# Splitting the projections between ScalarE, VectorE and GpSimd, and moving layer 2's weight preparation into layer 1

## The diff under test

In the attention, `rc` is no longer made where there is no rotary step: ACT makes the high part straight from PSUM (with the bias where there is one), VectorE subtracts it from PSUM, and the bank is free only after that. The remainder stands behind the first head's maxima of its slice instead of ahead of them. The low part is made by GpSimd. In the causal layers the three blocks of 128 columns are reduced in one operation and the last two maxima are joined eight heads at a time. Layer 2's factors are loaded with the other weights, and multiplied at the start of layer 1; GpSimd scales the experts' weights in layer 1, two experts a turn; the clearing of rows stands in the route stage.

```diff
-        proj_act = Steps(sem("proj_act"), "rows cols" if bias else "both")
         proj_pe = Steps(sem("proj_pe"), "rows cols" if rope else "both")
         rope_dve = Steps(sem("rope_dve"), "rows cols")
         rope_pool = Steps(sem("rope_pool"), "rows cols")
         split_act = Steps(sem("split_act"), "high middle")
-        split_dve = Steps(sem("split_dve"), "rest low")
+        split_dve = Steps(sem("split_dve"), "rest")
+        split_pool = Steps(sem("split_pool"), "low")
...
-            jobs += [("xnT", 2, xnT_act, "xnT"), ("proj", 2, proj_act, proj_act.names[-1])]
+            jobs += [("xnT", 2, xnT_act, "xnT"), ("proj", 2, split_dve, "rest")]
...
-                for part, made, step in ((0, split_act, "high"), (1, split_act, "middle"), (2, split_dve, "low")):
+                for part, made, step in ((0, split_act, "high"), (1, split_act, "middle"), (2, split_pool, "low")):
...
-                    if s == turn_new + 1 and new is not None and not rope:
-                        if causal:
-                            act.wait_ge(proj_pe.sem, proj_pe.at(new, "both"))
-                        else:
-                            act.wait_ge(M.ready, M.filled(t, "proj"))
-                        if exists(new - 1):
-                            act.wait_ge(split_dve.sem, split_dve.at(new - 1, "rest"))
-                        if bias:
-                            act.activation(m.rc[:, 0:N], new_bank[:, 0:N], ACT.Identity, bias=L.w["bA"])\
-                               .then_inc(proj_act.sem, 1)
-                            act.activation(m.rc[:, N:2 * N], new_bank[:, N:2 * N], ACT.Identity, bias=L.w["bB"])\
-                               .then_inc(proj_act.sem, 1)
-                        else:
-                            act.activation(m.rc[:, :], new_bank[:, :], ACT.Copy).then_inc(proj_act.sem, 1)
                     if s == 5 and prev is not None and project:
                         act.wait_ge(M.ready, M.filled(t, "turnO"))
                         act.activation(m.oT[:, :], m.M[:, 0:N], ACT.Copy).then_inc(oT_act.sem, 1)
                     if s == split and new is not None:
 
-                        ready = rope_pool if rope else proj_act
-                        act.wait_ge(ready.sem, ready.at(new, ready.names[-1]))
+                        if rope:
+                            act.wait_ge(rope_pool.sem, rope_pool.at(new, "cols"))
+                        elif causal:
+                            act.wait_ge(proj_pe.sem, proj_pe.at(new, "both"))
+                        else:
+                            act.wait_ge(M.ready, M.filled(t, "proj"))
 
                         if exists(new - 1):
                             act.wait_ge(parts_out.sem, parts_out.at(new - 1, "high"))
-                        act.activation(m.parts[:, 0, :, :], m.rc[:, :].rearrange("p (o n) -> p o n", o=2), ACT.Copy)\
-                           .then_inc(split_act.sem, 1)
+                        whole = (m.rc if rope else new_bank)[:, :].rearrange("p (o n) -> p o n", o=2)
+                        if bias:
+                            act.activation(m.parts[:, 0, 0, :], whole[:, 0, :], ACT.Identity, bias=L.w["bA"])
+                            act.activation(m.parts[:, 0, 1, :], whole[:, 1, :], ACT.Identity, bias=L.w["bB"])\
+                               .then_inc(split_act.sem, 1)
+                        else:
+                            act.activation(m.parts[:, 0, :, :], whole, ACT.Copy).then_inc(split_act.sem, 1)
...
+                def remainder():
+                    dve.wait_ge(split_act.sem, split_act.at(new, "high"))
+                    if exists(new - 1):
+                        dve.wait_ge(split_pool.sem, split_pool.at(new - 1, "low"))
+                    whole = (m.rc if rope else new_bank)[:, :].rearrange("p (o n) -> p o n", o=2)
+                    if bias:
+                        for o, b in enumerate(("bA", "bB")):
+                            r = dve.scalar_tensor_tensor(m.rest[:, o, :], whole[:, o, :], L.w[b], m.parts[:, 0, o, :],
+                                                         ALU.add, ALU.subtract)
+                    else:
+                        r = dve.tensor_tensor(m.rest[:, :, :], whole, m.parts[:, 0, :, :], ALU.subtract)
+                    r.then_inc(split_dve.sem, 1)
                 for s in range(SLICES):
-                    if s == split + 1 and new is not None:
-                        dve.wait_ge(split_act.sem, split_act.at(new, "high"))
-                        if exists(new - 1):
-                            dve.wait_ge(split_dve.sem, split_dve.at(new - 1, "low"))
-                        dve.tensor_tensor(m.rest[:, :, :], m.rc[:, :].rearrange("p (o n) -> p o n", o=2),
-                                          m.parts[:, 0, :, :], ALU.subtract).then_inc(split_dve.sem, 1)
+                    left = s == split + 1 and new is not None
...
-                                dve.tensor_reduce(m.rowmax[:, 0, h:h + 1], S[:, 0:128], AX.X, ALU.max)
-                                r = dve.tensor_reduce(m.rowmax[:, 1, h:h + 1], S[:, 128:384], AX.X, ALU.max)
+                                r = dve.tensor_reduce(m.rowmax[:, :, h:h + 1],
+                                                      S[:, 0:384].rearrange("p (k c) -> p k c", k=3), AX.X, ALU.max)
                             else:
-                                r = dve.tensor_reduce(m.rowmax[:, :, h:h + 1],
+                                r = dve.tensor_reduce(m.rowmax[:, 0:TT, h:h + 1],
                                                       S[:, :].rearrange("p (k c) -> p k c", k=TT), AX.X, ALU.max)
                             r.then_inc(max_dve.sem, 1)
+                            if left:
+                                remainder()
+                                left = False
                             if h % 8 == 7:
                                 half = h // 8
                                 hs = HEADS // 2 * half
-                                high, both = m.maxparts[:, half, :, 0:8], m.rowmax[:, :, hs:hs + 8]
+                                high, both = m.maxparts[:, half, :, 0:8], m.rowmax[:, 0:TT, hs:hs + 8]
                                 dve.wait_ge(max_dve.sem, max_dve.at(b, f"h{h}"))
+                                if causal:
+                                    dve.tensor_tensor(both[:, 1, :], both[:, 1, :], m.rowmax[:, 2, hs:hs + 8], ALU.max)\
+                                       .then_inc(join_dve.sem, 1)
+                                    dve.wait_ge(join_dve.sem, join_dve.at(b, f"half{half}"))
                                 if exists(b - 1):
                                     dve.wait_ge(shift_act.sem, shift_act.at(b - 1, f"half{half}"))
                                 dve.tensor_copy(high, both).then_inc(shift_dve.sem, 1)
...
                         for k in range(TT):
                             dve.tensor_scalar(m.xn[:, k, :], xtile(m.X, new, k, 1), m.mean_var[:, k, 0:1],
                                               m.rstd[:, k:k + 1], ALU.subtract, ALU.mult).then_inc(ln_dve.sem, 1)
-                    if s == split + 1 and new is not None:
-                        dve.wait_ge(split_act.sem, split_act.at(new, "middle"))
-                        if exists(new - 1):
-                            dve.wait_ge(parts_out.sem, parts_out.at(new - 1, "low"))
-                        dve.tensor_tensor(m.parts[:, 2, :, :], m.rest[:, :, :], m.parts[:, 1, :, :], ALU.subtract)\
-                           .then_inc(split_dve.sem, 1)
+                    if left:
+                        remainder()
...
+                if new is not None:
+                    pool.wait_ge(split_act.sem, split_act.at(new, "middle"))
+                    if exists(new - 1):
+                        pool.wait_ge(parts_out.sem, parts_out.at(new - 1, "low"))
+                    pool.tensor_tensor(m.parts[:, 2, :, :], m.rest[:, :, :], m.parts[:, 1, :, :], ALU.subtract)\
+                        .then_inc(split_pool.sem, 1)
...
+            latent.tensor(pe)
...
+                if t.t == -2:
+                    latent.last_moves(dve)
+            latent.first_moves(dve)
...
+                latent.gpsimd(pool, t.t)
...
+            def clear():
+                dve.memset(w.counts[:, :, :].rearrange("p k e -> p (k e)"), 0.0)
+                for gT in w.gT:
+                    dve.memset(gT, 0.0).then_inc(rows_dve.sem, 1)
+                dve.tensor_tensor(w.b2x[32:33, :], w.b2s[32:33, 0, :], w.b2s[32:33, 1, :], ALU.add)
+                dve.wait_ge(rows_dve.sem, rows_dve.at(0, "clear1"))
+                for gT in w.gT:
+                    dve.memset(gT[32:33, :], 1.0).then_inc(rows_dve.sem, 1)
...
+class LatentWeights:
+    def __init__(self, m, w):
+        self.m, self.w = m, w
+    def open(self, sem):
+        self.pe = Steps(sem("latent_pe"), "q qT v k value rows")
+        self.dve = Steps(sem("latent_dve"), "q qT v k value rows")
+    def tensor(self, pe):
+        m, w = self.m, self.w
```

(109 more changed lines are left out.)

## What the kernel has to compute

```python
# layers 0, 2, 3
scores = einsum(Q, K) * scale          # layers 2, 3: -inf above the diagonal
attn = softmax(scores, axis=-1)
out = einsum(attn, V)
# layer 2: the factors are joined first
k_eff = (W_dq.T @ W_uq.T @ W_uk).reshape(nh, hs, kvl)
v_eff = (W_uv.T @ W_o.T).reshape(kvl, nh, hs).transpose(1, 0, 2)
c_kv = x @ W_dkv.T
q = (x @ W_dq.T @ W_uq.T)
```

## Baseline

| what | us |
|---|---|
| median of 3 launches | 2044.34 (2040.53 to 2050.79) |
| the profiled execution | 2057.24, its span 2055.2 |
| busy: PE / PEld / DVE / ACT / POOL | 1644.0 / 1163.0 / 1150.2 / 897.0 / 562.6 |
| layer 0 (about 50 to 450 us): PE busy, 150:250 | 87.26 of 100 |
| layer 2's attention (about 1050 to 1400 us): PE busy, 1200:1300 | 91.47 of 100 |
| layer 3's attention (about 1700 to 2055 us): PE busy, 1800:1900 | 85.72 of 100 |
| row maxima of a head, causal: two reductions (L558, L559), mean of one | 0.284 and 0.413 |
| row maxima of a head, layer 0: one reduction of 512 columns (L561), mean | 0.684 |

### One profiled run, no edit

The page is one execution under the profiler, slowest core; times in us unless marked ns, Lnnn a source line. Parts: engine busy times, 40 slices in busy tenths (PEclk is TensorE's granted clock), DMA queues, the critical chain, the costliest instruction groups (busy, mean ns, idle before and its releaser), DMA issues. The chain is left out here.

```text
span 2055.2 us, 44659 instructions
## 1 busy us (share of the span) xinstructions
PE 1644.0 (80%) x12713; PEld 1163.0 (57%) x12729; DVE 1150.2 (56%) x3831; ACT 897.0 (44%) x2117; POOL 562.6 (27%) x825
## 2 busy tenths in 40 slices
PE   1788888867999749989985999996654867888887
PEld 0555555543444437769973666664553655666665
DVE  3666777744565334434435777774451226777874
ACT  0456666643444323335543566663001213555554
POOL 1011111111333335532222323331562003333331
PEclk9899999988999969999996999997556977999999
DMA  6322223319910000012215343340002314344452
GB/s 223 80 64 63 62 67 72 73 42 290 290 59 1 1 10 27 29 33 62 61 50 139 93 104 93 92 109 2 27 10 62 98 55 94 79 98 95 95 98 47
DMA packets 213893, 161.72 MB, mean 79 GB/s; under 512 B 21981, under 2 KB 196927, under 8 KB 213414
## 3 DMA queue, kind: packets, MB, share of 16 engines
q1 hardware_dynamic: 197936, 134.16, 25.7%
q0 software_dynamic: 10496, 19.31, 3.7%
q10 hardware_dynamic: 5366, 7.09, 1.0%
HBM read 69.11 MB, written 92.80 MB: 79 GB/s over the span
## 5 line engine op out<-in xcount | busy, mean ns | idle before, releaser
L458 ACT ACTIVATE prob<-T 128x384 f32<-128x384 f32 (+1 forms) x768 | 363.4, 525 | 111.1 <-PE T L281 74.8
L240 PE MATMUL S<-tri,ident_b 128*128 128x256 bf16 x512 | 149.3, 292 | 94.1 <-DMA stack<-parts_dram 54.0
L558 DVE TENSOR_REDUCE rowmax<-S 128x1 f32<-128x128 f32 x512 | 145.5, 284 | 121.2 <-PE S L259 118.5
L559 DVE TENSOR_REDUCE rowmax<-S 128x1 f32<-128x256 f32 x512 | 211.6, 413 | 0.0
L561 DVE TENSOR_REDUCE rowmax<-S 128x2 f32<-128x512 f32 x256 | 164.4, 684 | 55.9 <-PE S L263 55.9
L303 PE MATMUL O<-prob,vaug 128*32 128x256 f32 (+1 forms) x3072 | 189.6, 367 | 1.4 <-ACT prob L458 1.4
L674 POOL TENSOR_TENSOR X<-X,gated 128x256 f32 (+1 forms) x48 | 35.0, 729 | 435.7 <-DVE gated L619 433.3
L240 PE MATMUL T<-tri,ident_b 128*128 128x256 bf16 x512 | 146.9, 287 | 2.6 <-DMA stack<-shift 1.2
L259 PE MATMUL S<-stack 65*128 65x256 bf16 x512 | 147.2, 287 | 0.0
L279 PE MATMUL T<-stack 128*128 128x256 bf16 x512 | 145.9, 285 | 0.0
L446 ACT ACTIVATE oTn<-O 128x256 f32<-128x256 f32 x192 | 73.3, 382 | 147.9 <-PE O L303 145.3
(11 more groups left out here) (411 smaller groups left out, 4054.6 us busy)
## 6 DMA issues: line engine op xcount, KB each, us to landing
stack<-parts_dram SPq DMA_DIRECT2D x192, 192.0 KB, 4.1
parts_dram<-parts SPq DMA_DIRECT2D x96, 192.0 KB, 2.3
sparse_x<-zeros SPq DMA_DIRECT2D x1, 16896.0 KB, 61.8
sparse_y<-zeros SPq DMA_DIRECT2D x1, 16896.0 KB, 121.4
parts_dram<-parts SPq DMA_DIRECT2D x96, 128.0 KB, 1.9
parts_dram<-parts SPq DMA_DIRECT2D x96, 64.0 KB, 1.7
prob<-sparse_x SPq DMA_DIRECT2D x72, 64.0 KB, 1.8
sparse_y<-prob POOLq DMA_DIRECT2D x72, 64.0 KB, 1.8
```

The lines of the kernel that those rows point to most:

```text
L240: pe.matmul(bank[:, 0:384].rearrange("p (a c) -> p a c", a=3)[:, 0:3:2, :], m.ident_b[:, :], m.tri2[:, tri, :, :], start=True, stop=False, ...
L458: act.activation(m.prob[:, h % PRING, 0:W], m.T[h % 2][:, 0:W], ACT.Exp, scale=scale)\
L558: dve.tensor_reduce(m.rowmax[:, 0, h:h + 1], S[:, 0:128], AX.X, ALU.max)
L559: r = dve.tensor_reduce(m.rowmax[:, 1, h:h + 1], S[:, 128:384], AX.X, ALU.max)
```

## A guess before measuring

TensorE was taken to bound the attention, where only its stalls caused by other engines can shrink. The terms -13 + 2 - 19 - 8 + 13 - 2 = -27 us led from 2044 to 2017 us, range 1993 to 2040 us.

## Timing with the edit

Run time went up by 1.7%.

The changed kernel took 2081.02 us (2070.84 to 2085.84, 4 runs) against 2043.16 us before: ratio 1.0173, interval 1.0125 to 1.022. It is 38 us slower where 27 us less was forecast. Much of the difference between executions of one kernel goes with the clock that TensorE was granted, as a share of its full 2.4 GHz: 0.892 in this execution of before and 0.894 to 0.903 in 19 others of that kernel, 0.897 in the profiled one of the changed kernel and 0.890 to 0.894 in its three others.

The account below looks back on a forecast made before the run.

Parts of the forecast that it names:

- The failed step: Layer 2's attention: the stall for high part and maxima mostly goes, -1.2 us over 16 turns, -19 us.
- The step that was reasoned: Layer 2: VectorE's 14.3 us wait for the high part, then TensorE's 13.5 us for maxima, in ten turns, mostly goes.
- a term for it in layer 3 alone: Layer 3: low part takes about 1.26 us on GpSimd against 693 ns on VectorE, in the chain to the stack.
- Layer 3, forecast 13 us more by a later low part: Layer 3's chain to the stacks: slower low part and remainder waiting 0.4 us for maxima, 0.8 us a turn, +13 us.
- Layer 0, forecast 8 us less: Layer 0's attention: wait for the high part shrinks though bank M is held; half a microsecond a turn, -8 us.
- The hand-over, forecast 13 us less and 2 us back: Layer 1 to layer 2: loads, matmuls and scaling leave the path, -13 us; GpSimd's expert scaling may give back 2 us.
- The single reduction, forecast 2 us: Attention maxima: one reduction of about 550 ns for 284 + 413, mostly off the path, -2 us.
- The slower side: Layers 0 and 3 stall TensorE 2 us more a turn, layer 2's gain moves elsewhere; about 2058 us, chance slower 0.05.

## Looking back

### Why the prediction was wrong

**The main cause.** GpSimd's work on SBUF and VectorE's operations with two SBUF operands held each other up. With the subtraction that makes the low part (the last of the three bf16 parts of the projections) put back on VectorE, and nothing else, the ratio to the kernel before went from 1.0173 to 0.9935, about 48 us. A subtraction of the same size on GpSimd whose result nobody reads made the kernel slow again (1.0205). In the changed kernel VectorE's subtraction on sixteen columns takes 1.10 us instead of 0.17 us where it starts beside GpSimd's subtraction of 1.15 us, and ends with it, while VectorE operations with one operand in PSUM keep their 0.42 us. The page "SBUF — State Buffer" of the Trainium skill, section "SBUF: two separate sides", states this as an exclusive port pair that a VectorE operation with two SBUF inputs and a GpSimd operation that reads SBUF take in turn, each for its whole length. The traces agree for GpSimd's operations on 256 and 512 columns. They differ for a small one: beside GpSimd's power of 128x2 from SBUF, which takes 0.73 us, VectorE's maximum of 128x8 with both inputs in SBUF kept its 0.17 us in all 24 cases.

**The failed step: the new work on GpSimd was put at nothing in layer 2.** Layer 2 was forecast 19 us shorter and came out 9.6 us longer. The step that was reasoned held: VectorE's wait of 14.3 us in ten turns for the high part vanished, and with the low part on VectorE layer 2 is 16.6 us shorter than before (269.5 against 286.1 us). What the sum left out, without a reason, is what the subtraction on GpSimd does to VectorE there; it has a term for it in layer 3 alone, as a later transfer. In layer 2 this cost 26.2 us (295.7 against 269.5). GpSimd made the low part ahead of its gating and its update of X, so these two no longer ran while VectorE read maxima from PSUM, but while it mixed the gate from SBUF (770 and 559 ns instead of 346 and 349). With only that order changed in layer 2, the layer took 274.7 us and the kernel 2055.4 us, ratio 1.0048. So 21.0 of the 26.2 us came from what the low part pushed behind itself; of the other 5.2 us the runs do not say how much is the small subtraction and how much the low part's arrival, 0.3 us later.

**The clock took part of this.** In the last thirteen turns of layer 2 TensorE's granted clock fell to its lower level twelve times in the changed kernel, each time behind waits for VectorE that make 1.6 to 2.7 us. With the low part on VectorE these waits were 1.2 us and the clock fell three times, and a fall made a turn 19.0 us long instead of 17.7. That is an estimate of 12 of the 26.2 us (nine falls of 1.3 us). The falls come behind the waits; no run kept the waits and changed the clock, so that the waits bring them on is likely and not shown.

**Layer 3, forecast 13 us more by a later low part.** The stage grew by 4.8 us in the profile, but three profiles with this same layer 3 took 316.4, 326.2 and 325.9 us at granted clocks of 0.91, 0.89 and 0.90. At the full clock a turn took 20.8 us, and 20.3 us before, and 20.6 us with the low part on VectorE. So the sign held and the size was about half of the forecast, a third of it by the low part; single turns scatter by some 0.5 us. TensorE's wait for the stacks grew from 20.4 to 22.0 us in nine turns, 0.2 us a turn. The forecast had 0.8 us a turn; its own terms (1.26 less 0.69 us, and 0.4 us for one head's maxima) add up to 0.97. GpSimd's subtraction measured 1.17 us. Here it is the gate's operation, with its inputs in SBUF, that stands under the low part, 857 ns instead of 411.

**Layer 0, forecast 8 us less, came out 3.8 us more.** The forecast took VectorE's wait of 17.9 us in eight turns for the high part as one that reaches TensorE, and left half a microsecond a turn of it, because PSUM bank M is now held until the remainder is made. That wait did vanish, but TensorE had stood only 1.8 us for maxima in these turns before; its main wait, for the output, was 16.7 us before and is 16.7 us after, and VectorE now waits for the scores, 50.0 us instead of 25.7. So there was nothing to gain. The held bank makes TensorE wait 1.4 us a turn, but with ACT's copy put back that wait was gone and the layer took 350.5 us (349.3 with the bank held). Nor is it the low part: 349.6 us with that on VectorE. At the full clock a turn is 23.9 us instead of 23.4 to 23.5; what makes up these 0.4 us is open, and the remainder behind the first maxima was not tried alone.

**The hand-over, forecast 13 us less and 2 us back.** By the trace it was 10.5 us less: 14.3 us went between the last update and the next statistics, and 3 to 4 us came back before, most of it at the start of layer 1, where VectorE first moves the products of the factors. But with only this part of the change made the whole kernel showed nothing (1.0003, interval 0.9977 to 1.0029). The stage's term was right; that it reaches the end one for one is not shown.

**The single reduction, forecast 2 us.** The estimate of 550 ns was met (553 ns). At the full clock its worth is about 0.15 us a turn of layer 2 (17.7 against 17.9 us), about 2 us, by one profile with each form; the wholes with one and with two reductions (0.9935 and 0.9958) have overlapping intervals.

**The slower side** was given a chance of 0.05, by a later low part and a held bank, and put at 2058 us. Its own terms, 2 us more in each of 32 turns and the 19 us of layer 2 lost, give 2100 us from 2017. The held bank was put to the test and was not the cause. With the low part as late as in the changed kernel, but behind the gating, layer 2 was 21.0 us shorter, so a later low part was not the cause there; in layer 3 it was not tried apart. Contention between the two engines was not among the rivals.

### What to carry to other kernels

Before work moves to another engine, look at what that engine will run beside. For work that moves to GpSimd, list what VectorE does in that stretch and where its operands lie: here operations with two SBUF inputs, down to sixteen columns, stood behind GpSimd's operations of 256 and 512 columns to their end, while those that read PSUM ran on. Place GpSimd's SBUF work under VectorE's PSUM reads, and look at what the moved operation pushes behind itself in GpSimd's order; here this second effect was four times the first in layer 2. An engine's wait is worth its time only where TensorE, or whatever bounds the stage, waits behind it: TensorE stood 13.5 us in ten turns for VectorE's maxima in layer 2, and 1.8 us in eight turns of layer 0. Compare stages at the same granted clock, turn by turn if need be. A shorter stage is not a shorter kernel until the whole is timed.

### What the runs showed of the hardware

- A VectorE subtraction of 128x16 took 1.10 us beside a GpSimd subtraction of 1.15 us, 0.17 us alone. The blocking goes both ways: GpSimd's gating took 1219 ns with VectorE's low part beside it, 733 ns without.
- Beside GpSimd's operations of 256 and 512 columns VectorE's reductions from PSUM kept their time (553 to 560 ns for three blocks of 128 columns, 681 to 694 ns for 512 columns), and so did operations of 256 columns with one operand in PSUM and one in SBUF (407 to 422 ns).
- Beside a GpSimd operation of 128x2 that takes 0.73 us, a VectorE operation of 128x8 with both inputs in SBUF kept its 0.17 us, 24 times of 24 in the changed kernel.
- TensorE's granted clock had two levels in these traces. A product of 128x256 took 0.27 us at the upper and 0.40 to 0.42 us at the lower. One fall made a turn of layer 2 1.3 us longer (17.7 to 19.0 us), and over 19 executions of the kernel before the longest (2061.3 us) had a mean clock of 0.894 and the shortest (2041.6 us) one of 0.902.
- VectorE's subtraction of 128x512 with one operand in PSUM took 680 ns, with both in SBUF 692 ns: reading PSUM cost nothing there. The form with a bias, two halves of 128x256, took 474 ns each.
- One reduction of 384 columns into three results took 553 ns, where 128 and 256 columns apart took 284 and 413 ns.
